# Pair tables turned after five half-taps, input low half ahead of the output scatters, message product ahead of the first gate's convolution product

**Profile.** One profiled execution on the slowest core, in us unless ns is written; L12 is line 12 of the kernel. 1 busy time (PEld: TensorE's weight loads), 2 busy tenths in 40 slices (PEclk: granted clock), 3 DMA queues, 4 the chain that ended last, 5 costly groups with the idle time before them and its releaser, 6 DMA issues.

```text
span 974.6 us, 19766 instructions
## 1 busy us (share of the span) xinstructions
PE 862.2 (88%) x5811; PEld 759.1 (78%) x5811; DVE 671.4 (69%) x2245; ACT 452.2 (46%) x1129; POOL 620.6 (64%) x695
## 2 busy tenths in 40 slices
PE   3899999999999999999999999999999999668980
PEld 3888988888888888878888888888888888446760
DVE  5367777677777877777777777777777776667440
ACT  3344544444444555445455555554545545224430
POOL 3445666666666656667666677766766665657774
PEclk9899999999999999999999999999999999757985
DMA  5004111111110112111111111111111111354310
GB/s 150 23 23 78 33 34 33 33 33 33 34 34 23 49 42 56 56 56 40 39 46 49 52 55 49 55 55 55 55 31 40 49 39 56 103 136 107 94 45 11
DMA packets 80592, 50.64 MB, mean 52 GB/s; under 512 B 15675, under 2 KB 76363, under 8 KB 80407
## 3 DMA queue, kind: packets, MB, share of 16 engines
q1 hardware_dynamic: 61894, 31.14, 12.0%
q0 software_dynamic: 9024, 16.61, 5.2%
q10 hardware_dynamic: 9618, 2.22, 1.3%
HBM read 30.92 MB, written 21.10 MB: 53 GB/s over the span
## 4 chain that ended last, share of the span: by engine, by line
PE 28%; DVE 21%; POOL 20%; issue 19%; ACT 6%; DMA 2%; DVEq 2%; ACTq 1%; POOLq 1%; SPq 0%
PE psum L1433 7%; POOL out L639 6%; PE psum L1435 6%; PE psum L1434 6%; POOL h_lo L688 3%; POOL work L693 3%; POOL xnT_lo L675 2%; PE psum L1443 2%; POOL row L629 2%; DVE stats L944 2%; POOL sorted_rows L620 2%; PE psum L1577 2%; DVE work L1314 2%; ACT h L833 2%; ACT h_hi L849 1%
## 5 line engine op out<-in xcount | busy, mean ns | idle before, releaser
L1433 PE MATMUL psum<-h_hi,wt_hi 128*128 128x256 f32 x832 | 249.9, 300 | 0.0
L1435 PE MATMUL psum<-h_hi,wt_lo 128*128 128x256 f32 x832 | 238.1, 286 | 0.0
L1434 PE MATMUL psum<-h_lo,wt_hi 128*128 128x256 f32 x832 | 238.1, 286 | 0.0
L639 POOL DMA_INDIRECT out<-t_out,ids x156 | 154.5, 990 | 56.5 <-issue 43.4
L1433 PEld LDWEIGHTS psum<-h_hi,wt_hi 128*128 128x128 f32 x832 | 158.1, 190 | 7.3 <-issue 3.8
L1434 PEld LDWEIGHTS psum<-h_lo,wt_hi 128*128 128x128 f32 x832 | 158.0, 190 | 2.7
L1435 PEld LDWEIGHTS psum<-h_hi,wt_lo 128*128 128x128 f32 x832 | 157.8, 190 | 0.0
L620 POOL DMA_INDIRECT sorted_rows<-row,slot x124 | 125.9, 1015 | 48.4 <-issue 25.4
L629 POOL TENSOR_TENSOR row<-veps,minus_half 128x4 f32<-128x4 f32 x32 | 33.4, 1043 | 88.6 <-DVE veps L952 88.6
L693 POOL TENSOR_TENSOR work<-xnT,work 128x512 f32<-128x512 f32 x32 | 41.0, 1280 | 58.2 <-ACT work L871 58.2
L759 ACT ACTIVATE t_hid<-psum,t_w 32x128 f32<-32x128 f32 x156 | 43.2, 347 | 72.8 <-PE psum L1462 68.5
(11 more groups left out here) (240 smaller groups left out, 2268.8 us busy)
## 6 DMA issues: line engine op xcount, KB each, us to landing
rows_in<-sorted_rows SPq DMA_DIRECT2D x156, 66.0 KB, 1.9
x_nat<-in_x SPq DMA_DIRECT2D x32, 256.0 KB, 3.3
adj_nat<-in_adj SPq DMA_DIRECT2D x32, 256.0 KB, 3.0
out<-t_out,ids POOLq DMA_INDIRECT x156
sorted_rows<-row,slot POOLq DMA_INDIRECT x124, 2.4
sorted_rows<-fill_row ACTq DMA_DIRECT2D x17, 66.0 KB
work<-in_L_gnn_conv_w SPq DMA_DIRECT2D x1, 1088.0 KB, 9.7
sorted_rows<-fill_row SPq DMA_DIRECT2D x16, 66.0 KB
```

What stands on the lines that cost most here:

```text
L639: pool.indirect_dma_start(out=out_rows[:, :], out_offset=bass.IndirectOffsetOnAxis(ap=ids[:, n.par, t:t + 1].bitcast(u32), axis=0), in_=t_ ...
L1433: pe.matmul(dst, wh, hi, start=start, stop=False)
L1434: pe.matmul(dst, wh, lo, start=False, stop=False)
L1435: return pe.matmul(dst, wl, hi, start=False, stop=stop)
```

**Timings so far.**

| what | value |
|---|---|
| measured time, median of 3 | 977.42 us (975.77 to 977.58) |
| the profiled execution: time, span | 976.32 us, 974.6 us |
| PE, DVE, POOL, ACT busy | 862.2 (88%), 671.4 (69%), 620.6 (64%), 452.2 (46%) us |
| granted clock of PE, 100 to 800 us | 1.00 in every stretch of 100 us |
| first and last turning of the pair tables (L1557) | 28.8 and 815.7 us, 31 steps between them |
| message product (L1656) of one step | starts 514.68 us, the next product 515.67 us |
| one indirect scatter on POOL (L639, L620) | 0.99 and 1.02 us busy, about 0.3 us of issue before it |
| PE's wait for the attention product (L1577 <- L659) | 5.4 us in all, 9 times |
| idle time of DVE ahead of L1295, step shown below | 1.74 us, until ACT's first convolution output (L833) |

**Reference program.**

```python
def gnn(x, mask):                      # x is the layer-normalised input
    h = relu(bn(conv1(x^T)))           # 1 tap
    h = bn(conv2(h))                   # 17 taps, the kernel makes 25 half-taps of them
    x_conv = relu(h + x^T)^T
    s = x @ w_se.T + b_se              # 3 numbers per node: the "pairs" of the kernel
    dist = |s_n|^2 + |s_m|^2 - 2 s_n.s_m
    A = exp(-dist) * mask
    msg = relu(x @ w_msg.T + b_msg)    # the message product
    x_nmp = A @ msg
    gi = [x_conv, x_nmp] @ w_ih.T + b_ih; gh = x @ w_hh.T + b_hh
    r = sigmoid(gi_r + gh_r); z = sigmoid(gi_z + gh_z)
    n = tanh(gi_n + r * gh_n)
    return (1 - z) * n + z * x
x = x + gnn(layernorm(x), adj)
x = x + expert_of_argmax(layernorm(x))
```

**Change tried.** On PE the transposes of the pair tables stand behind five half-taps instead of three, the distance product behind eleven instead of nine, and close and scores behind fourteen instead of twelve. The message product of `front` stands ahead of the first gate's convolution product. On DVE the low part of the pair tables is written ahead of the last addition for the candidate (`w_ok`). On POOL the attention product stands ahead of the input's normalisation, the four row scatters are together, the low half of the input stands ahead of all output scatters, and the last of the four output scatters stands between the two low halves of the first convolution's output.

```diff
 POOL step
                     wait_quad(pool, xnT_done, front + (-2))
-                    rstd_and_normalize(front)
+                    input_rstd(front)
 ...
                     pool.tensor_tensor(att[:, q.par, :], work[:, E_, :], adjT[:, q.par, :], ALU.mult
                                        ).then_inc(att_ok, 1)
+                if front.exists() and q.exists():
+                    normalize(front)
                 if is_sorted(old):
 ...
-                    scatter_rows(old, range(0, 2))
+                    scatter_rows(old)
                 if back.exists() and q.exists():
                     end_norm(back)
-                if is_sorted(old):
-                    scatter_rows(old, range(2, QG))
                 n = pick_at(q, 3)
-                if n.exists() and q.exists():
-                    scatter_results(n, range(0, 2))
                 if front.exists():
                     wait_quad(pool, xnT_hi_ok, front)
                     pool.tensor_tensor(xnT_lo[:, p, :], xnT[:, p, :], f(xnT_hi[:, p, :]), ALU.subtract
                                        ).then_inc(xnT_lo_ok, 1)
                 if n.exists() and q.exists():
-                    scatter_results(n, range(2, TG))
+                    scatter_results(n, range(0, TG - 1))
+                    if not front.exists():
+                        scatter_results(n, range(TG - 1, TG))
 ...
                                        ).then_inc(odd_lo_ok, 1)
+                    if n.exists() and q.exists():
+                        scatter_results(n, range(TG - 1, TG))
                     wait_quad(pool, less_hi_ok, front)
 DVE step
                     dve.scalar_tensor_tensor(out=work[:, W_, :], in0=work[:, TR, :], scalar=1.0,
                                              in1=work[:, GH, :], op0=ALU.add, op1=ALU.mult).then_inc(rgh_ok, 1)
+                if front.exists():
+                    wait_quad(dve, pairs_hi, front)
+                    x_raw = msg[:, p, :, D:MSG_COLS + SE]
+                    dve.tensor_tensor(pair_rows(6, 6 + 2 * SE, AWAY + 6), both(x_raw, 2 * SE),
+                                      both(f(pair_rows(0, 2 * SE)), 2 * SE), ALU.subtract).then_inc(pairs_ok, 1)
+                if q.exists():
                     wait_quad(dve, rgh_ok, q)
                     wait_quad(dve, gate_n_i, q)
                     dve.tensor_tensor(work[:, W_, :], bank[6], work[:, W_, :], ALU.add).then_inc(w_ok, 1)
 ...
                 if front.exists():
 
-                    wait_quad(dve, pairs_hi, front)
-                    x_raw = msg[:, p, :, D:MSG_COLS + SE]
-                    dve.tensor_tensor(pair_rows(6, 6 + 2 * SE, AWAY + 6), both(x_raw, 2 * SE),
-                                      both(f(pair_rows(0, 2 * SE)), 2 * SE), ALU.subtract).then_inc(pairs_ok, 1)
 PE step
-                    conv2(q, range(0, 3))
+                    conv2(q, range(0, 5))
                     wait_quad(pe, pairs_ok, q)
 ...
                     last.then_inc(pairs_turned, 1)
-                    conv2(q, range(3, 9))
+                    conv2(q, range(5, 11))
                     wait_quad(pe, pair_lr_ok, q)
                     pe.matmul(bank[2], pair_l[:], pair_r[:], start=True, stop=True).then_inc(dist_done, 1)
-                    conv2(q, range(9, 12))
+                    conv2(q, range(11, 14))
 ...
                     turn_close(back)
                     score(back)
                 if q.exists():
-                    conv2(q, range(12, 15))
+                    conv2(q, range(14, 15))
 ...
-                if q.exists():
-                    wait_quad(pe, xc_hi_ok, q)
-                    wait_quad(pe, xc_lo_ok, q)
-                    block_of(W_IH_CONV, bank[4], xc_hi[:, s, :], xc_lo[:, s, :], False, True).then_inc(gate_r, 1)
                 if front.exists():
                     wait_quad(pe, adjT_ok, front)
                     if q.exists():
                         wait_quad(pe, gh_ok, q)
 ...
                         last = pe.matmul(msg_ps[g // 2][:, g % 2, :], xnT[:, p, g * 128:g * 128 + 128],
                                          wmsg[:], start=True, stop=True)
                     last.then_inc(msg_done, 1)
+                if q.exists():
+                    wait_quad(pe, xc_hi_ok, q)
+                    wait_quad(pe, xc_lo_ok, q)
+                    block_of(W_IH_CONV, bank[4], xc_hi[:, s, :], xc_lo[:, s, :], False, True).then_inc(gate_r, 1)
```

More of the change, by code:

```diff
@@ L558, in link, with input_rstd, normalize @@
                 pool.wait_ge(pool_setup, done_ops[0])
-            def rstd_and_normalize(q):
+            def input_rstd(q):
+                wait_quad(pool, ln1_nv, q)
+                pool.tensor_tensor(rstd[:, q.par, :], veps[:, q.par, :], minus_half[:], ALU.pow).then_inc(ln1_rstd, 1)
+            def normalize(q):
                 p = q.par
-                wait_quad(pool, ln1_nv, q)
-                pool.tensor_tensor(rstd[:, p, :], veps[:, p, :], minus_half[:], ALU.pow).then_inc(ln1_rstd, 1)
                 pass_quad(pool, ln1_rstd, q, pool_passed)
@@ L579, in _ @@
             link(pool.memset(ones_bf[:], -float(PLACE)))
-            rstd_and_normalize(Quad(0))
+            input_rstd(Quad(0))
+            normalize(Quad(0))
             pool.wait_ge(bn_vec, 1)
@@ L612, in routing_setup, with scatter_rows @@
                 pool.sem_inc(state_zero, 1)
-            def scatter_rows(q, graphs):
+            def scatter_rows(q):
                 wait_quad(pool, ids_ok, q)
@@ L618, in scatter_rows @@
                 pass_quad(pool, slots_ok, q, pool_passed)
-                for g in graphs:
+                for g in range(QG):
                     pool.indirect_dma_start(
```

**Estimate beforehand.** The prediction took PE to bound the 32 steps: 977.4 us, less 30 (pair tables), 10 (input's low half) and 2 (attention product), plus 6 taken back, gives 941 us, with a range of 932 to 957 us.

**Outcome.** The edit saved 1.3% of the run time.

The changed kernel takes 965.06 us (median of 4, 963.67 to 967.2) against 977.5 us (median of 4): ratio 0.9873, 95% interval 0.9846 to 0.9901. It is 12.4 us faster, where 36 us were forecast. The profiled execution took 967.2 us, its span is 965.4 us. Lines of the changed kernel are numbered anew: the pair tables are turned at L1565 (L1557 before), the message product is L1660 (L1656), DVE's product ahead of the candidate is L1320 (L1314), the candidate's addition L1330 (L1318), and the write of the tables' low part happens to be L1325 in both.

The account below looks back on a forecast made before the run.

Parts of the forecast that it names:

- the give-back: 6 us taken back for the later first gate's product, earlier arrival at close and scores, and DVE's lost slack.
- PE bounds the steps: Through the 32 steps PE is busy nearly all the time and loses time only at three meeting places.
- The wait at the tables goes: PE's pair-table transposes: arriving 0.7 us later, tables ready sooner, 1.4 us against a 1.1 us wait; 30 us gained.
- The 1.96 us product of DVE: DVE, L1314: tables no longer wait for the addition behind this product, so are ready at 518.7 instead of 519.4 us.
- POOL's moves: Input's low half ahead of two output scatters, 10 us; attention product no longer behind normalisation, perhaps 2 us.
- The first gate's product 1.0 us later: On PE, behind the message product; ACT's tanh starts about 0.4 us later, delaying the tables' high parts and the candidate.
- The rival outcome: Later gate product carries through to close and scores, costing say 1.6 us a step: about 984 us; chance of slower 0.05.

**Why the prediction was wrong.**

The direction was right and the size was three times too large: 941 us forecast with a range of 932 to 957 us, 965.06 us measured. The step that failed is the give-back. The prediction freed 42 us of PE's waits and took back 6 us for what the new order costs the other engines; with 12.4 us gained, 29.6 us would have had to stand there.

**The main cause.** The change puts DVE's small write of the pair tables' low part ahead of the addition that finishes the gate's candidate. That write waited 0.24 to 0.43 us for ACT and was then held until a POOL instruction was through: it took 0.98 to 1.11 us instead of 0.20 us, in all 31 steps from the second on. Put back alone behind the addition, the kernel took 943.39 us instead of 965.06 us: 21.7 us, nearly the whole distance to the forecast. The candidate feeds ACT's tanh, POOL's difference and DVE's last gate operation, and DVE's long list for routing and expert tiles begins behind that. In one step with an expert tile of each kernel, the gate's last operation ended 5.77 us behind the start of the second convolution before the change, 5.81 us with the write ahead, and 4.60 us with the write behind. So the write used up what the other moves had brought there. How much of it is the wait and how much the hold was not run apart; by one step's rows they are 0.42 and 0.79 us.

**PE bounds the steps.** The prediction took PE's idle time as time to be had, because PE was 88% busy. It freed that idle time: the waits of 31.0 us at the tables and 11.8 us for the low half of the input are gone. But the steps from the first to the last turning of the tables became only 5.9 us shorter (786.8 to 780.9 us). Each step is a ring: PE, ACT, DVE and POOL each wait for one another's result of the same or the last step. With the changed order on PE and DVE alone and POOL's as before, where the prediction had 30 us of gain, the 31.0 us wait at the tables went, one of 37.5 us stood at the attention product, and the kernel took 994.46 us, 17 us slower than before. A part of these 17 us is PE's clock: in six of the steps it was granted at 0.5, 1.2 GHz, for 3.4 us behind that wait, which never happened between 100 and 800 us before the change.

**The wait at the tables goes.** It went, and the number fits: the prediction had the tables ready 1.5 us behind the convolution's start, and the trace shows 1.6 us (601.48 against 599.84). But that is luck in part. The prediction had them ready so late because DVE's product took 1.96 us; in the changed kernel the product took 0.69 us and ended 0.2 us behind the convolution's start, and the wait and the hold of the write filled the rest. What the prediction left out is the neighbour: it counted what the write gains by going first and charged nothing to the addition that now comes second.

**The 1.96 us product of DVE.** The prediction used this duration as a property of the instruction. It is a collision with a POOL instruction that started just ahead: where POOL's started 0.05 us or more behind it, the same instruction took 0.68 us. The changed POOL order has a result scatter ahead of that POOL instruction, and so moved it out of the way in the steps with expert tiles. With the POOL order alone the kernel took 947.69 us, 29.3 us faster, where the prediction credited POOL's moves with 12 us; how much of it is this collision and how much are the other POOL moves was not run apart. The collision also went with the changed order on PE and DVE alone, as the product then waited for ACT and POOL's instruction came 0.6 us behind its start. The write placed next then ran into that same POOL instruction.

**The four row scatters.** Beside the write, the give-back of 6 us missed a second place. The four row scatters of POOL, each about 1.3 us with its issue, now all stand ahead of two small operations that DVE's logits need. In the ten steps without expert tiles these started about 2 us late, one of DVE's operations behind them then met POOL's write of the input's low half (1.27 us instead of 0.29 us), PE waited up to 1.4 us for the onehot, and those steps grew from 23.01 to 24.21 us. With the two operations back between the scatters alone, these steps took 22.32 us and the kernel 955.96 us, 9.1 us less; the steps with expert tiles rose by 0.3 us. In six of them another small DVE operation was held for 2.77 us; that this is the reason was not shown by a run.

**The first gate's product 1.0 us later.** The prediction saw a delay of 0.4 us for ACT's first tanh. The trace has DVE waiting for that tanh 0.6 us in most steps with expert tiles. With the message product back behind the gate's product the kernel took 958.06 us, 7.0 us less, so the move cost something. It did not cost it simply by the delay: DVE's product, though it waited, ended 0.2 us behind the convolution's start against 1.5 us before, as it no longer met POOL. With the message product back, the gate's last operation ended 6.0 us behind the convolution's start, later than the 5.8 us of the changed kernel, and the steps with expert tiles were shorter by 0.2 us all the same. So that distance alone does not set a step's length, and by what path the 7.0 us arise is open. The rival outcome, slower than before overall, did not come.

**The half-taps.** Undoing their shift alone left the time at 966.27 us: in this kernel they brought nothing. What they would bring with the write put back was not run, nor was any kernel with two of the repairs at once. The effects do not add up one by one: put back alone, the write, the message product and the half-taps gave 21.7, 7.0 and -1.2 us, 27.5 us in all; undone together they gave 17.4 us.

**On the collision.** The Trainium skill, "SBUF — State Buffer", section "Who interferes with whom", says that a DVE instruction with two SBUF inputs contends with a GpSimd (POOL) instruction that reads SBUF, and one with at most one SBUF input, outside the two-port modes, does not. The traces agree: the table write reads two SBUF tiles and took 0.99 us, ending with the POOL instruction; the addition reads one from PSUM and, with the write put back behind it, took 0.69 us beside the same POOL instruction. Had that been asked of the 1.96 us row before the forecast, the hold on the write could have been foreseen.

**What to carry to other kernels.**

When engines hand work to each other in a ring, idle time of the busiest engine is not by itself time to be had: follow, for each instruction that is moved ahead, what now stands behind it, and to whom that goes. A small instruction put ahead of one on the ring costs its wait and whatever may hold it, not its duration alone. When a DVE instruction's time is much above that of its peers of the same shape, look for a POOL instruction beside it; then look which of the two a new order will bring together, and put the held one where nobody waits.

**What the runs showed of the hardware that was not expected.**

- A DVE operation with two SBUF inputs was held until the POOL elementwise instruction beside it ended, and the trace counts the hold as its busy time: 128x48 elements took 0.20 us alone and 0.99 us beside POOL, 128x512 elements 0.68 us and 1.96 us. In 31 of 31 steps of the changed kernel the 128x48 write ended 0.06 or 0.07 us behind the POOL instruction.
- The hold can span two POOL instructions in a row: a write of 128x4 elements took 0.15 us alone and 2.77 us in six steps, and ended 0.03 us behind the second one.
- Which of the two is held goes with their order, as far as the times on record tell (an operation listed 0.03 or 0.05 us ahead of POOL's was held too). In the kernel before, the 128x512 product took 1.95 us where POOL's instruction had started 0.02 to 0.04 us ahead of it; where POOL's started 0.05 to 0.2 us behind, the product took 0.68 us and POOL's 1.75 to 1.9 us instead of 1.4 us (three steps).
- One with an operand in PSUM was not held: with the table write put back, the candidate's addition took 0.69 us in all 31 steps, while POOL's instruction had started 0.1 to 0.3 us ahead of it and ended 0.6 us behind it.
- A wait of about 1.1 us of PE in a step, in the run with the changed order on PE and DVE alone, was followed six times in 31 steps by 3.4 us at a granted clock of 0.5 (1.2 GHz).
- The message product behind a wait of 0.16 to 0.18 us for ACT took 1.34 or 1.35 us for its eight matmuls, and 1.27 us without one, at a granted clock of 1.00.
